# Loads in order of first use, set-up behind the first products, stacked operands in one piece, new orders

## The chip, the core and the metric

The kernel runs on one core of a Trainium2 chip. The metric is the time of one execution on the device in microseconds (us). Engines: PE (TensorE, with PEld for its weight loads), DVE (VectorE), ACT (ScalarE), POOL (GpSimd), SP (the queue that issues the DMAs).

## What is computed

Four layers run over 32 graphs of 256 nodes with 256 features; each is added to its input and normalised. All share one 256x256 adjacency matrix.

```python
x = _layernorm(x + _L0_gnn_ref(x, adj, ...))   # a: q, k, v; 8 heads of 32; masked softmax; out @ Wo
x = _layernorm(x + _L1_gnn_ref(x, adj, ...))   # b: deg * (x @ Wi + b) + adj @ (x @ Wj)
x = _layernorm(x + _L2_gnn_ref(x, adj, ...))   # b: graph attention, one head
x = _layernorm(x + _L3_gnn_ref(x, adj, ...))   # c: 4 graph attention heads; d: one more, feed-forward, norm
```

## The kernel before

**Streams.** The work on a graph is cut into four streams, a to d (the comments above), and each into steps such as `q`, `k`, `v`, `scores` (one per head), `normalise`, `turn` (four 128x128 transpositions on PE), `mix`, `out`. `TABLE` (line 51) gives each step a place on each engine: place % 100 is its rank in the engine's list, place // 100 says how many iterations behind it runs. `order` (line 139) sorts the lists and `run` (line 339) executes them: iteration i does step s of graph i minus its delay. So five graphs are in flight, there are 37 iterations, and what an engine does next is fixed by its list alone. Semaphores guard every hand-over, and an engine that waits holds all that stands behind in its list.

**Attention a.** `aq`, `ak` and `av` multiply with operands split into a high and a low part (12 products of 128x256 each). ACT writes the high part of q and k (`a_qh`, `a_kh`, line 718), DVE the low one (`a_ql`, `a_kl`, line 974). SP then stacks three parts of 32 rows per head into `a_qs` and `a_ks` with 96 rows (`stack`, line 406): twelve DMAs for q, twelve for k, each of 64 KB and SBUF to SBUF. `a_scores` (line 487) of head 0 waits for both stacks; a head is then one product of two tiles. DVE adds the mask (line 988), ACT takes the exponential (736), DVE the reciprocal (1002), POOL divides (1237), PE transposes (437), ACT copies (708). `k` shares its PSUM bank with the transpositions and so comes after the last `turn` of the graph before.

**Set-up.** SP issues all loads at the start: `xT` and `x` of graph 0, nine for set a under one semaphore (the adjacency, Wq, bq, Wk, bk, Wv, Wo, bv, bo), six for b, thirteen for c. DVE waits for all nine of set a (line 875), then makes the float adjacency, the mask `neg`, the degrees and `bv_wide`; PE transposes the adjacency and multiplies `bv_wide` with Wo; DVE adds `bo` (885). ACT copies the high parts of Wq, Wk, Wv, DVE takes the low ones (888). POOL waits for `attn_bias` before its first step and PE for all of it before the first q. After the first `ak` DVE runs `fold_b` (folds of line 900, `deg_bias`, `row_of`, diagonals 919); behind the score steps of graph 0 it folds `u3`, of graph 1 `u5`. POOL makes the low parts of W1 and W3 (1215, 1219) after its first step.

## Time and profile before

| | us |
|---|---|
| median of 3 runs | 1825.69 (1823.37 to 1826.03) |
| the profiled execution | 1825.34 |
| its span in the profile | 1823.6 |
| busy: PE / PEld | 1686.5 / 1473.8 |
| busy: DVE / ACT / POOL | 1488.2 / 1219.5 / 929.8 |

The span is what the profile covers, and the rows below are made on it. PE's busy time is a sum over stages with different limits, so the table of stretches is read first. In the chain of waits each piece starts where what it waited for ended.

### The profile page before, as it was taken

What the parts mean: (1) busy time and instruction counts of PE and PEld (TensorE: products, weight loads), DVE (VectorE), ACT (ScalarE), POOL (GpSimd) and SP (SyncE); (2) the same over time, 40 slices, a digit from 0 to 9 for tenths busy, and PEclk for the clock granted to TensorE, in tenths of its full rate; (3) what the DMA queues carried; (4) which work ended last, traced back from release to release, by engine and by line L of the source; (5) the groups of instructions that cost most, each with busy time, mean ns of one, the idle gap of its engine ahead of it and who ended that gap; (6) DMA issues with size and microseconds to landing.
All of it is one profiled execution on the core that took longest, in us unless ns stands there. A gap on an engine that the chain in (4) does not pass through costs nothing.

```text
span 1823.6 us, 39142 instructions
## 1 busy us (share of the span) xinstructions
PE 1686.5 (92%) x11024; PEld 1473.8 (81%) x11024; DVE 1488.2 (82%) x5056; ACT 1219.5 (67%) x3372; POOL 929.8 (51%) x1647
## 2 busy tenths in 40 slices
PE   2567999999999999999999999999999999998875
PEld 2445888888888888888888888888888889877663
DVE  4435789888888898888888898988888889888763
ACT  2435777777777787777777777777777777764541
POOL 2233555555555555556555555555655555643331
PEclk8668999999999999999999999999999999999996
DMA  6122222221111212221111212222111121200000
GB/s 204 41 47 47 48 47 52 52 48 35 42 40 48 52 46 52 52 52 39 40 41 41 52 46 52 52 52 52 34 40 40 46 52 46 47 13 7 7 6 12
DMA packets 94312, 82.97 MB, mean 46 GB/s; under 512 B 14784, under 2 KB 94016, under 8 KB 94144
## 3 DMA queue, kind: packets, MB, share of 16 engines
q1 hardware_dynamic: 94272, 82.51, 18.4%
q8 instruction: 17, 0.28, 0.1%
q14 instruction: 23, 0.19, 0.0%
HBM read 23.73 MB, written 8.39 MB: 18 GB/s over the span
## 4 chain that ended last, share of the span: by engine, by line
PE 86%; DVE 7%; ACT 2%; issue 2%; SPq 2%; DMA 1%; POOL 0%; DVEq 0%; POOLq 0%; ACTq 0%
PE bk_cm L453 10%; PE bk_cm L532 9%; PE bk_d L444 8%; PE bk_at L437 7%; PE bk_d L633 6%; PE bk_b L444 6%; PE bk_cm L633 6%; PE bk_as L453 5%; PE bk_b L532 5%; PE bk_as L495 4%; PE bk_ao L513 3%; PE bk_ao L444 3%; PE bk_ct L437 3%; PE bk_at L453 3%; PE bk_b L437 1%
## 5 line engine op out<-in xcount | busy, mean ns | idle before, releaser
L1237 POOL TENSOR_SCALAR a_p<-a_p,a_inv 128x256 f32<-128x256 f32 x512 | 256.5, 513 | 296.2 <-DVE a_inv L1002 296.1
L736 ACT ACTIVATE a_p<-a_s,a_max 128x256 f32<-128x256 f32 x512 | 254.7, 502 | 35.9 <-DVE a_max L988 35.9
L988 DVE CUSTOM_DVE_ANT_0 a_s<-bk_as,neg 128x256 f32<-128x256 f32 x512 | 195.7, 419 | 93.6 <-PE bk_as L495 89.1
L1237 POOL TENSOR_SCALAR c_p<-c_p,c_inv 128x256 f32<-128x256 f32 x256 | 144.0, 574 | 243.3 <-DVE c_inv L1108 243.3
L708 ACT ACTIVATE a_pT<-bk_at 128x512 f32<-128x512 f32 x256 | 151.7, 593 | 65.1 <-PE bk_at L437 62.3
L495 PE MATMUL bk_as<-a_ks,a_qs 96*128 96x256 f32 x512 | 133.4, 344 | 48.9 <-DMA a_ks<-a_kl 31.5
L437 PE MATMUL bk_at<-ident,a_p 128*128 128x128 f32 x1024 | 165.0, 285 | 11.2 <-ACT a_pT L708 6.8
L750 ACT ACTIVATE c_p<-c_s,c_nm 128x256 f32<-128x256 f32 x320 | 159.9, 505 | 12.6 <-DVE c_s L1056 7.7
L453 PE MATMUL bk_cm<-c_pT_h,wh_h 128*128 128x256 f32 x512 | 158.7, 310 | 9.9 <-DVE c_hT L1117 8.1
L437 PEld LDWEIGHTS bk_at<-ident,a_p 128*128 128x128 f32 x1024 | 120.1, 144 | 42.5 <-issue 14.3
L1200 POOL TENSOR_TENSOR norm_ve<-norm_mv,eps 128x2 f32<-128x2 f32 x160 | 31.1, 194 | 227.8 <-DVE norm_mv L956 227.8
L453 PE MATMUL bk_cm<-c_pT_l,wh_h 128*128 128x256 f32 x512 | 144.4, 282 | 0.0
L453 PE MATMUL bk_cm<-c_pT_h,wh_l 128*128 128x256 f32 x512 | 144.2, 282 | 0.0
L495 PEld LDWEIGHTS bk_as<-a_ks,a_qs 96*128 96x128 f32 x512 | 92.1, 202 | 61.9 <-issue 34.7
L819 ACT ACTIVATE c_h<-bk_cm 128x258 f32<-128x258 f32 x32 | 12.3, 385 | 183.6 <-PE bk_cm L633 183.6
L1247 POOL TENSOR_SCALAR c_nf<-neg,c_f 128x256 f32<-128x256 f32 x256 | 123.9, 499 | 13.6 <-DVE c_f L1093 13.6
L633 PE MATMUL bk_d<-w,c_hT 128*128 128x258 f32 x512 | 119.0, 385 | 5.5 <-DVE c_hT L1117 5.5
L1202 POOL TENSOR_TENSOR norm_rstd<-norm_ve,minus_half 128x2 f32<-128x2 f32 x160 | 112.1, 701 | 12.5
L633 PE MATMUL bk_cm<-w,c_hT 128*128 128x258 f32 x512 | 116.8, 380 | 0.0
L807 ACT ACTIVATE c_e<-bk_cm 128x512 f32<-128x512 f32 x128 | 75.0, 586 | 62.1 <-PE bk_cm L453 62.1
L1056 DVE SCALAR_TENSOR_TENSOR c_s<-c_s 128x512 f32<-128x512 f32 x160 | 115.5, 722 | 0.0
L633 PEld LDWEIGHTS bk_d<-w,c_hT 128*128 128x128 f32 x512 | 95.9, 192 | 19.9 <-DVE c_hT L1117 6.8
(205 smaller groups left out, 5537.4 us busy)
## 6 DMA issues: line engine op xcount, KB each, us to landing
a_qs<-a_qh SPq DMA_DIRECT2D x256, 64.0 KB, 2.0
a_ks<-a_kh SPq DMA_DIRECT2D x256, 64.0 KB, 2.0
a_xT<-in_xT_dram SPq DMA_DIRECT2D x32, 256.0 KB, 2.9
a_x<-in_x_dram SPq DMA_DIRECT2D x32, 256.0 KB, 2.8
a_qs<-a_ql SPq DMA_DIRECT2D x128, 64.0 KB, 2.0
a_ks<-a_kl SPq DMA_DIRECT2D x128, 64.0 KB, 2.0
out_dram<-c_out SPq DMA_DIRECT2D x32, 256.0 KB, 2.2
c_hT<-in_a_dram SPq DMA_DIRECT2D x1, 1024.0 KB, 8.6
```

Source lines behind the costliest of these rows:

```text
L437: last = pe.transpose(dst[:, c, r * P:(r + 1) * P], src[:, r, c * P:(c + 1) * P], ident[:])
L444: last = pe.matmul(dst[:, m, :], lhsT[:, k, m * P:(m + 1) * P], rhs[:, k, :], start=(k == 0), stop=(k == chunks - 1))
L453: last = pe.matmul(dst[:, m, :], a[:, k, m * P:(m + 1) * P], b[:, k, :], start=(n == 0), stop=(n == 2 * len(pairs) - 1))
L495: last = pe.matmul(bk_as[:, m, :], a_qs[:, h, m * P:(m + 1) * P], a_ks[:, h, :], start=True, stop=True)
L532: last = pe.matmul(flat, a[:, k, m * P:(m + 1) * P], b[:, k, :, :].rearrange("p a b -> p (a b)"), start=(n == 0), stop=(n == 2 * len(pairs ...
L633: last = pe.matmul(flat, c_hT[:, k, m * P:(m + 1) * P], w5[:, k, :], start=(k == 0), stop=(k == HC - 1))
L708: act.activation(dst, src, ACT.Copy).then_inc(done.sem, 1)
L736: last = act.activation(a_p[:, h % 2, m, :], a_s[:, h % 2, m, :], ACT.Exp, bias=a_max[:, h % 2, m:m + 1], scale=-1.0, accum_out=a_sum[:, h ...
L750: last = act.activation(p[:, m, :], s[:, m, :], ACT.Exp, bias=nm[:, m:m + 1], scale=-1.0, accum_out=total[:, m:m + 1])
L988: last = dve.tensor_tensor_reduce(a_s[:, h % 2, m, :], bk_as[:, m, :], neg[:, m, :], -SCALE, HUGE, ALU.add, ALU.min, a_max[:, h % 2, m:m + 1])
L1237: last = pool.tensor_scalar(p[:, m, :], p[:, m, :], inv[:, m:m + 1], 1.0, ALU.mult, ALU.mult)
L1247: last = pool.tensor_scalar(nf[:, m, :], neg[:, m, :], f1(m), 1.0, ALU.add, ALU.mult)
```

## The change

The loads come in the order in which they are used, each with a semaphore for its first user: `xT`; Wq and bq; Wk and bk; Wv; the adjacency, Wo, bv and bo; `x`; set b. Set c is issued after the stacks of graph 0. ACT copies Wq's high part when it is there, those of Wk and Wv after its first `x` step. PE's first q waits for one low weight part, k for two, v for three. The masks (`masks`) and `attn_bias` move behind DVE's first k, the products that they need behind PE's first v (`adj_turn`, in other PSUM banks). The folds of `u3` go to graph 1 and of `u5` to graph 2, W3's high part behind ACT's first `out`, its low part behind POOL's first `b.x`. `a_qs` and `a_ks` are laid out so that the two heads that a DMA writes (h and h + 4) lie side by side: a destination of 2 KB in one piece per partition in place of two of 1 KB. No product is dropped or added; there are still 24 stack DMAs.

`TABLE` is laid out anew. PE's list now reads, from q to the first scores of the same graph: q, turn 6, c.wh 2, turn 7, c.turn 0, d.x, c.scores 2, k, c.wh 3, v, c.turn 1, b.scores, d.ffn1, c.scores 3, mix 1, c.mix 0, c.turn 2, b.turn, scores 0 (ranks 19 to 37 of 56). Before, q stood at rank 26, k at 40 and the scores at the head of the next iteration's list.

```diff
@@ -50,88 +50,88 @@
 TABLE = {
     "a": [
-        ("x", 0, None, None, 3, 0, 3),
-        ("q", 0, 26, 3, 25, None, 0),
-        ("k", 0, 40, 13, 36, None, 1),
-        ("v", 0, 45, None, 41, None, None),
-        ("scores", 0, 100, 27, 101, None, None),
-        ("mix", 0, 122, None, None, 117, 202),
-        ("turn", 7, 137, None, 133, None, None),
-        ("mix", 1, 143, None, None, None, None),
-        ("out", 0, 213, 147, 207, 203, None),
-        ("norm", 0, None, 159, None, None, None),
...
+        ("x", 0, None, None, 2, 4, 2),
+        ("q", 0, 19, 3, 13, None, 0),
+        ("k", 0, 26, 8, 19, None, 1),
+        ("v", 0, 28, None, 26, None, None),
+        ("scores", 0, 37, 16, 30, None, None),
+        ("mix", 0, 111, None, None, 117, 103),
+        ("turn", 7, 122, None, 116, None, None),
+        ("mix", 1, 133, None, None, None, None),
+        ("out", 0, 151, 136, 127, 209, None),
+        ("norm", 0, None, 215, None, None, None),
...
     "b": [
-        ("x", 0, 312, 243, 313, 218, None),
-        ("out", 0, 407, 338, None, 321, None),
...
+        ("x", 0, 253, 239, 244, 222, None),
+        ("out", 0, 347, 331, None, 320, None),
...
     "c": [
-        ("x", 0, 424, 356, 421, None, None),
-        ("f", 0, 427, 358, 424, None, None),
-        ("wh", 0, 428, 402, 426, None, None),
-        ("mix", 0, 452, 425, 449, None, None),
-        ("join", 0, 520, 451, 519, 502, None),
...
+        ("x", 0, 401, 344, 347, None, None),
+        ("f", 0, 406, 347, 351, None, None),
+        ("wh", 0, 407, 351, 401, None, None),
+        ("mix", 0, 434, 417, 428, None, None),
+        ("join", 0, 455, 440, 446, 500, None),
...
     "d": [
-        ("scores", 0, 525, 457, 530, None, None),
-        ("ffn1", 0, 551, None, 547, None, None),
-        ("ffn2", 0, 553, 532, None, 519, None),
...
+        ("scores", 0, 504, 445, 500, None, None),
+        ("ffn1", 0, 531, None, 524, None, None),
+        ("ffn2", 0, 538, 524, None, 518, None),
...
@@ -217,7 +217,7 @@
...
-        a_qs, a_ks = sb("a_qs", [3 * DH, H0, N], F32R), sb("a_ks", [3 * DH, H0, N], F32R)
+        a_qs, a_ks = sb("a_qs", [3 * DH, HG, DC, N], F32R), sb("a_ks", [3 * DH, HG, DC, N], F32R)
...
@@ -282,6 +282,7 @@
         a_loaded, b_loaded, c_loaded = signal("a_loaded"), signal("b_loaded"), signal("c_loaded")
+        wq_loaded, wk_loaded, wv_loaded = signal("wq_loaded"), signal("wk_loaded"), signal("wv_loaded")
...
@@ -374,20 +375,24 @@
         @block.sync
...
-            loads_a = [(adj_i, rows(adj)), (w_raw[0], rows(Wq)), (bqc[:], bq),
-                       (w_raw[1], rows(Wk)), (bkc[:], bk), (w_raw[2], rows(Wv)),
-                       (wo[:], rows(Wo)), (bvc[:], bv), (bor, wide(bo))]
+            loads_a = [(adj_i, rows(adj)), (wo[:], rows(Wo)), (bvc[:], bv), (bor, wide(bo))]
...
-            sp.dma_start(a_xT[:], graph_rows(xT, 0)).then_inc(xT_loaded.sem, 16)
-            sp.dma_start(a_x[:], graph_rows(x, 0)).then_inc(x_loaded.sem, 16)
-            for sig, loads in ((a_loaded, loads_a), (b_loaded, loads_b), (c_loaded, loads_c)):
+            def load(sig, loads):
                 for dst, src in loads:
                     sp.dma_start(dst, src).then_inc(sig.sem, 16)
...
+            load(xT_loaded, [(a_xT[:], graph_rows(xT, 0))])
+            load(wq_loaded, [(w_raw[0], rows(Wq)), (bqc[:], bq)])
+            load(wk_loaded, [(w_raw[1], rows(Wk)), (bkc[:], bk)])
+            load(wv_loaded, [(w_raw[2], rows(Wv))])
+            load(a_loaded, loads_a)
+            load(x_loaded, [(a_x[:], graph_rows(x, 0))])
+            load(b_loaded, loads_b)
...
@@ -409,10 +414,18 @@
                     sp.wait_ge(low_set.sem, low_set.at(g))
...
-                            sp.dma_start(dst[r * DH:(r + 1) * DH, j:H0:HG, :].bitcast(F32),
+                            sp.dma_start(dst[r * DH:(r + 1) * DH, j, :, :].bitcast(F32),
                                          part[j * DH:(j + 1) * DH, :, :].bitcast(F32)).then_inc(stacked.sem, 16)
...
+            def stack_first(stack_keys):
...
+                def step(g, k):
+                    stack_keys(g, k)
+                    if isinstance(g, int) and g == 0:
+                        load(c_loaded, loads_c)
+                return step
...
@@ -420,12 +433,12 @@
             run(sp, SYNC, {
                 ("a", "q"): stack(a_qs, (a_qh, a_ql, a_qh), ql_set, q_stacked),
-                ("a", "k"): stack(a_ks, (a_kh, a_kh, a_kl), kl_set, k_stacked),
+                ("a", "k"): stack_first(stack(a_ks, (a_kh, a_kh, a_kl), kl_set, k_stacked)),
...
-        LOADED = {"a": 9 * 16, "b": 6 * 16, "c": (H3 + 9) * 16}
+        LOADED = {"a": 4 * 16, "b": 6 * 16, "c": (H3 + 9) * 16}
...
@@ -457,18 +470,17 @@
...
             pe.wait_ge(ident_set.sem, 1)
-            pe.wait_ge(adjf_set.sem, 1)
-            turn(bk_at, adj_f).then_inc(adjT_in.sem, 1)
-            pe.wait_ge(bvw_set.sem, 1)
-            for k in range(DC):
-                last = pe.matmul(bk_as[:, 0, :], bv_wide[:, k, :], wo[:, k, :], start=(k == 0), stop=(k == DC - 1))
-            last.then_inc(ab_in.sem, 1)
-            pe.wait_ge(a_loaded.sem, LOADED["a"])
-            pe.wait_ge(adjT_set.sem, 1)
-            pe.wait_ge(ab_set.sem, 1)
-            pe.wait_ge(w_low_set.sem, 3)
             pe.wait_ge(consts_set.sem, 2)
+            def adj_turn():
...
+                pe.wait_ge(adjf_set.sem, 1)
+                turn(bk_b, adj_f).then_inc(adjT_in.sem, 1)
+                pe.wait_ge(bvw_set.sem, 1)
+                pe.wait_ge(a_loaded.sem, LOADED["a"])
+                for k in range(DC):
+                    last = pe.matmul(bk_cm[:, 0, :], bv_wide[:, k, :], wo[:, k, :], start=(k == 0), stop=(k == DC - 1))
+                last.then_inc(ab_in.sem, 1)
...
@@ -492,7 +504,7 @@
...
-                    last = pe.matmul(bk_as[:, m, :], a_qs[:, h, m * P:(m + 1) * P], a_ks[:, h, :],
+                    last = pe.matmul(bk_as[:, m, :], a_qs[:, h % HG, h // HG, m * P:(m + 1) * P], a_ks[:, h % HG, h // HG, :],
...
@@ -668,15 +680,20 @@
...
+            def av_first(g, k):
+                once(av, (w_low_set, 3))(g, k)
+                if isinstance(g, int) and g == 0:
+                    adj_turn()
...
             def bx_first(g, k):
                 bx(g, k)
                 if isinstance(g, int) and g == 0:
...
             run(pe, PE, {
-                ("a", "q"): aq, ("a", "k"): ak, ("a", "v"): av, ("a", "scores"): a_scores,
+                ("a", "q"): once(aq, (w_low_set, 1)), ("a", "k"): once(ak, (w_low_set, 2)), ("a", "v"): av_first, ("a", "scores"): a_scores,
...
-                ("b", "x"): once(bx_first, (b_loaded, LOADED["b"]), (u2_set, 1)), ("b", "z"): once(b_z, (w1_low_set, 1)), ("b", "near"): b_near_,
+                ("b", "x"): once(bx_first, (b_loaded, LOADED["b"]), (u2_set, 1), (adjT_set, 1)), ("b", "z"): once(b_z, (w1_low_set, 1)), ("b", "near"): b_near_,
...
@@ -690,12 +707,19 @@
         @block.scalar
...
-            act.wait_ge(adjT_in.sem, 1)
-            act.activation(adjT[:], bk_at[:], ACT.Copy).then_inc(adjT_set.sem, 1)
-            act.wait_ge(a_loaded.sem, LOADED["a"])
-            act.wait_ge(ident_set.sem, 1)
-            for w_h, w in zip((wq_h, wk_h, wv_h), w_raw):
-                act.activation(w_h[:], w, ACT.Copy).then_inc(w_high_set.sem, 1)
+            act.wait_ge(wq_loaded.sem, 2 * 16)
+            act.activation(wq_h[:], w_raw[0], ACT.Copy).then_inc(w_high_set.sem, 1)
...
+            def wkv_high():
+                act.wait_ge(wk_loaded.sem, 2 * 16)
+                act.activation(wk_h[:], w_raw[1], ACT.Copy).then_inc(w_high_set.sem, 1)
+                act.wait_ge(wv_loaded.sem, 16)
+                act.activation(wv_h[:], w_raw[2], ACT.Copy).then_inc(w_high_set.sem, 1)
...
+            def adjT_copy():
+                act.wait_ge(ident_set.sem, 1)
+                act.wait_ge(adjT_in.sem, 1)
+                act.activation(adjT[:], bk_b[:], ACT.Copy).then_inc(adjT_set.sem, 1)
...
@@ -855,8 +879,8 @@
...
             run(act, SCALAR, {
-                ("a", "x"): ax, ("a", "q"): aq, ("a", "k"): ak, ("a", "v"): after(av, w1_high, w3_high),
-                ("a", "scores"): a_scores, ("a", "turn"): a_turn, ("a", "out"): a_out,
+                ("a", "x"): after(ax, wkv_high), ("a", "q"): aq, ("a", "k"): ak, ("a", "v"): after(av, w1_high, adjT_copy),
+                ("a", "scores"): a_scores, ("a", "turn"): a_turn, ("a", "out"): after(a_out, w3_high),
                 ("b", "x"): after(bx, u2_copy), ("b", "z"): b_z, ("b", "f"): bf, ("b", "scores"): b_scores, ("b", "turn"): b_turn,
...
@@ -872,23 +896,23 @@
...
-            dve.wait_ge(a_loaded.sem, LOADED["a"])
...
-            dve.tensor_tensor(attn_bias[:], bk_as[:, 0, :], bor, ALU.add).then_inc(ab_set.sem, 1)
             for n, (w_h, w_l) in enumerate(((wq_h, wq_l), (wk_h, wk_l), (wv_h, wv_l))):
...
-            dve.wait_ge(neg_set.sem, 2)
...
+            def masks():
+                dve.wait_ge(a_loaded.sem, LOADED["a"])
+                dve.tensor_copy(adj_f[:], adj_i).then_inc(adjf_set.sem, 1)
+                dve.wait_ge(consts_set.sem, 2)
+                for k in range(DC):
+                    last = dve.tensor_scalar(bv_wide[:, k, :], ones[:], bvc[:, k:k + 1], None, ALU.mult)
+                last.then_inc(bvw_set.sem, 1)
+                dve.wait_ge(adjf_set.sem, 1)
+                dve.tensor_scalar(neg[:], adj_f[:], 0.0, MASKED, ALU.is_equal, ALU.mult).then_inc(neg_set.sem, 1)
+                dve.tensor_reduce(deg[:], adj_f[:], AX_X, ALU.add).then_inc(neg_set.sem, 1)
+                dve.wait_ge(neg_set.sem, 2)
+                dve.wait_ge(ident_set.sem, 1)
...
@@ -913,6 +937,8 @@
...
                 written[0] += H3 + 2
+                dve.wait_ge(ab_in.sem, 1)
+                dve.tensor_tensor(attn_bias[:], bk_cm[:, 0, :], bor, ALU.add).then_inc(ab_set.sem, 1)
...
@@ -992,9 +1018,9 @@
             def a_scores_first(g, h):
                 a_scores(g, h)
-                if isinstance(g, int) and g == 0:
+                if isinstance(g, int) and g == 1:
                     fold_u3(h // DC, h % DC)
-                if isinstance(g, int) and g == 1:
+                if isinstance(g, int) and g == 2:
                     fold_u5(h)
...
@@ -1172,7 +1198,7 @@
...
             run(dve, DVE, {
-                ("a", "q"): aq, ("a", "k"): after(ak, fold_b), ("a", "scores"): a_scores_first, ("a", "normalise"): a_normalise,
+                ("a", "q"): aq, ("a", "k"): after(ak, masks, fold_b), ("a", "scores"): a_scores_first, ("a", "normalise"): a_normalise,
...
@@ -1202,31 +1228,34 @@
...
-            pool.wait_ge(ab_set.sem, 1)
...
-            def w_low():
...
             def ax_first(g, k):
                 ax(g, k)
                 if isinstance(g, int) and g == 0:
-                    w_low()
+                    pool.wait_ge(w1_high_set.sem, 1)
+                    for t in range(2):
+                        last = pool.tensor_tensor(w1_l[:, :, t, :], w1_raw[t], w1_h[:, :, t, :].bitcast(F32), ALU.subtract)
+                    last.then_inc(w1_low_set.sem, 1)
...
+            def bx_first(g, k):
...
+                if isinstance(g, int) and g == 0:
+                    pool.wait_ge(db_set.sem, 1)
+                bx(g, k)
+                if isinstance(g, int) and g == 0:
+                    pool.wait_ge(w3_high_set.sem, 1)
+                    for h in range(H3):
+                        last = pool.tensor_tensor(w3_l[:, :, h, :], w3_raw[h], w3_h[:, :, h, :].bitcast(F32), ALU.subtract)
+                    last.then_inc(w3_low_set.sem, 1)
             def a_mix(g, h):
...
+                if isinstance(g, int) and g == 0:
+                    pool.wait_ge(ab_set.sem, 1)
                 pool.wait_ge(x_loaded.sem, x_loaded.at(g))
...
@@ -1296,7 +1325,7 @@
             run(pool, POOL, {
                 ("a", "x"): ax_first, ("a", "mix"): a_mix, ("a", "normalise"): a_normalise, ("a", "out"): power(n0),
-                ("b", "x"): once(bx, db_set, 1), ("b", "near"): power(n1), ("b", "f"): bf, ("b", "out"): power(n2),
+                ("b", "x"): bx_first, ("b", "near"): power(n1), ("b", "f"): bf, ("b", "out"): power(n2),
...
```

## Rows read from the trace of the kernel before

**Rows 1.** The page's first line.
```profile
span 1823.6 us, 39142 instructions
```

**Rows 2.** Stretches: from:to, length, busy PE, PEld, DVE, ACT, POOL; clock, DMA share.
```profile
0.00:40.73 40.73, 9.70 (x45) 8.10 (x45) 17.23 (x33) 9.34 (x17) 10.00 (x16) 0.87 0.76 223
40.73:81.57 40.84, 22.75 (x116) 16.81 (x117) 17.37 (x79) 15.50 (x46) 9.07 (x17) 0.63 0.20 46
...
163.58:207.00 43.42, 37.66 (x237) 30.70 (x237) 32.55 (x122) 27.43 (x80) 23.00 (x41) 0.93 0.21 49
...
1531.00:1581.90 50.90, 50.90 (x347) 45.19 (x345) 45.30 (x156) 37.71 (x107) 28.82 (x51) 1.00 0.18 41
1581.90:1823.60 241.70, 190.73 (x1055) 157.85 (x1053) 165.04 (x492) 112.83 (x290) 86.23 (x155) 0.94 0.03 9
```

**Rows 3.** The chain of waits, 0 to 330: start us, length us, what.
```profile
5.82 5.43 DMA c_pT<-in_bo_dram
...
15.82 1.64 POOL a_xT_l L1209
...
18.92 2.92 PE bk_as L453 x12
21.86 0.85 ACT a_qh L718 x2
22.84 0.89 DVE a_ql L974 x2
...
38.61 2.03 DMA a_ks<-a_kl
...
67.29 2.92 PE bk_at L453 x12
```

**Rows 4.** DMA issues from 0 to 60: KB each, us to landing.
```profile
bqc<-in_bq_dram SPq DMA_DIRECT2D x1, 1.0 KB, 3.6
```

**Rows 5.** Timeline of the start: start us, length us, engine, line, what.
```profile
4.80 0.47 SPq L390 DMA_DIRECT2D wo<-in_WoT_dram  x1
5.31 0.47 SPq L390 DMA_DIRECT2D bvc<-in_bv_dram  x1
...
25.50 0.41 DVE L900 CUSTOM_DVE_ANT_0 c_pT<-w,c_s 128x256 f32<-128x256 f32 x1
...
29.88 4.94 DVE L911 TENSOR_SCALAR row_of<-ones,ident 128x128 fp32r<-128x128 f32 x4
...
32.26 2.48 POOL L1219 TENSOR_TENSOR w_l<-c_p,w_h 128x512 fp32r<-128x512 f32 x2
...
35.20 0.88 DVE L919 TENSOR_SCALAR c_o<-ident,u 128x128 f32<-128x128 f32 x4
```

**Rows 6.** Instructions on `a_ks`: ns min/median/max, first and last start.
```profile
L412 SPq DMA_DIRECT2D a_ks<-a_kh x256: 585/597/629, 31.6 to 1575.0; - x128
...
DMA to landing us min/median/max: 2.0/2.0/2.5
```

**Rows 7.** Instructions on `a_x`, same columns.
```profile
L397 SPq DMA_DIRECT2D a_x<-in_x_dram x31: 388/389/587, 123.3 to 1604.4; - x31
```

**Rows 8.** Timeline of SP in a steady period.
```profile
812.23 2.51 SPq L412 DMA_DIRECT2D a_ks<-a_kl  x4
```

**Rows 9.** The chain of waits in a steady period.
```profile
803.89 1.42 PE bk_at L453 x12
...
810.17 1.40 PE bk_cm L532 x6
...
812.45 0.44 PE bk_ct L437 x4
...
816.16 1.73 PE bk_d L444 x8
...
818.76 0.24 PE bk_as L495 x2
...
841.31 1.00 PE bk_ao L513 x16
```

More of the change, by code:

```diff
@@ new lines @@
+        ("scores", 3, 46, 27, 41, None, None),
+        ("normalise", 2, None, 30, None, 19, None),
+        ("turn", 1, 48, None, 40, None, None),
+        ("scores", 4, 49, 32, 45, None, None),
+        ("normalise", 3, None, 33, None, 21, None),
+        ("turn", 2, 52, None, 43, None, None),
+        ("scores", 5, 54, 38, 50, None, None),
+        ("normalise", 4, None, 41, None, 101, None),
+        ("turn", 3, 100, None, 48, None, None),
+        ("scores", 6, 102, 43, 103, None, None),
+        ("normalise", 5, None, 46, None, 103, None),
@@ L96 @@
-        ("mix", 0, 403, None, 404, None, None),
-        ("out", 0, 407, 338, None, 321, None),
-        ("norm2", 0, None, 352, None, None, None),
+        ("x", 0, 253, 239, 244, 222, None),
+        ("z", 0, 303, 248, 249, None, None),
+        ("z", 1, 312, 254, 305, None, None),
+        ("near", 0, 317, 300, None, 308, None),
+        ("norm1", 0, None, 305, None, None, None),
+        ("x2", 0, None, None, None, None, None),
+        ("f", 0, None, 307, 321, 311, None),
+        ("scores", 0, 330, 311, 325, None, None),
@@ new lines @@
+        ("wh", 1, 415, 358, 408, None, None),
+        ("wh", 2, 421, 404, 415, None, None),
+        ("wh", 3, 427, 410, 420, None, None),
+        ("scores", 0, 410, 352, 407, None, None),
+        ("scores", 1, 414, 355, 411, None, None),
+        ("normalise", 0, None, 356, None, 406, None),
+        ("scores", 2, 425, 409, 423, None, None),
+        ("normalise", 1, None, 401, None, 410, None),
+        ("turn", 0, 423, 406, 417, None, None),
+        ("scores", 3, 432, 414, 431, None, None),
@@ L1209, in ax @@
                 pool.tensor_tensor(a_xT_l[:], a_xT[:], a_xT_h[:].bitcast(F32), ALU.subtract).then_inc(xT_low_set.sem, 1)
-            def w_low():
-                pool.wait_ge(w1_high_set.sem, 1)
-                for t in range(2):
-                    last = pool.tensor_tensor(w1_l[:, :, t, :], w1_raw[t], w1_h[:, :, t, :].bitcast(F32), ALU.subtract)
-                last.then_inc(w1_low_set.sem, 1)
-                pool.wait_ge(w3_high_set.sem, 1)
-                for h in range(H3):
-                    last = pool.tensor_tensor(w3_l[:, :, h, :], w3_raw[h], w3_h[:, :, h, :].bitcast(F32), ALU.subtract)
-                last.then_inc(w3_low_set.sem, 1)
             def ax_first(g, k):
```

91 lines of the change are left out of this document (28 added, 63 removed).

## The prediction, made before the changed kernel was run

> **What bounds the kernel now.** The first view to read is the table of stretches, cut where TensorE starts the first score product of a graph; I call these marks S0, S1 and so on to S31. The profiled span is 1823.6 us [rows 1]; the profiled execution took 1825.34 us and the median of the three runs is 1825.69 us, so a sum made on the span gets 2 us added. In the stretch from 1531.0 to 1581.9 PE is busy for 50.90 of 50.90 us at the full clock [rows 2]. From S4 at 207.0 to S31 at 1581.9 there are 27 intervals, 50.92 us on average. So in three quarters of the time TensorE never waits, and the new orders can't shorten it: no product is dropped or made smaller. What they can do there is put a wait in.
>
> The rest is the start (40.7 us to S0, PE busy 9.7), four filling intervals (S0 to S4, 166.3 us; the first is 40.8 us with 22.8 us of PE, the last 43.4 with 37.7) and the drain after S31 (241.7 us, PE busy 190.7) [rows 2]. That is where time can be saved.
>
> The chain of waits says how the start runs: the last load that everybody waits for, `bo`, lands at 11.25; the set-up, then GpSimd's `a_xT_l` (until 17.46), then the first q product at 18.92, `a_qh` and `a_ql`, then 24 stack DMAs on SP, the last issued at 38.61 and landed 2.03 us later [rows 3]. A filling interval ends on the k product (67.29, 2.92 us at the low clock), its two copies, twelve k DMAs and the landing [rows 3].
>
> **Loads and set-up.** q now waits for the loads of `xT`, `Wq` and `bq` alone, which are the first three on SP. `bq` is issued at about 1.8 and took 3.6 us to land [rows 4], so 5.4. ScalarE makes `wq_h` and `a_xT_h` (about 0.6 each, an estimate from the 0.85 of `a_qh`, which is written in two halves), GpSimd `a_xT_l` in 1.64, and q starts near 8.2; the q product ends 2.92 later at 11.1, `a_ql` at 13.0 [rows 3]. Before that was 23.7: 10.7 us are won. Wk and Wv are issued by 3.8, so they are there when k (11.1) and v (14.0) want them. SP has issued the 17 loads that still stand first (0.5 us apart) by 9.3 and is free at 13.0; the big loads of set c, which stood ahead, now stand behind the 24 stack DMAs, where only the next `xT` is queued behind them, and that isn't needed for 20 us.
>
> DVE's set-up moves behind `a_kl` (about 15.8). Its masks wait for the four loads of set a, of which `bo` is issued at 5.3 and, with the 5.43 of its row, lands at 10.7 [rows 3]; that wait stands behind q's and k's work on DVE, so nobody is held. Masks and bias scaling are four short kinds, an estimate of 2 us; then come the folds, which took 10.6 us from 25.50 to 36.08 [rows 5]. In them four `row_of` writes took 4.94 us while GpSimd ran its low parts [rows 5]; only `w1_l` is left beside them now. Were the slow ones as fast as the 128x128 writes just behind them (0.88 for four), it would be some 5 us less. So DVE is ready for its first scores between 23 and 29. On TensorE the transposed adjacency and the bias product (3 us) come after v and before S0, in time that waits for DMAs. Their cost is nothing while S0 is later than 20.
>
> The folds for `u3` and `u5` go to the second and third graph. In the fill each stands in the round trip from DVE's scores to the next score product, as before. GpSimd's `w3_l` (two rows of 2.5 us [rows 5]) goes from the start, where it was hidden, between two normalisations of the third graph: 0 to 5 us, I take 3.
>
> **The stack DMAs** carry the case. Now each writes two pieces of 1 KB per partition that lie 4 KB apart; afterwards one of 2 KB. Its issue on SP took 597 ns, in the middle of 585 to 629, and 2.0 us to land [rows 6]; a load of `a_x` took 389 ns [rows 7], though it moves four times the bytes. Issues follow 0.04 us apart: in the steady part four of them take 2.51 us [rows 8]. So one costs 0.637 now. The bounds after the change are 0.637 (nothing changes) and 0.42 (as the load, whose SBUF side is already one run per partition). I take 0.42, since the strided SBUF side is what sets the stack DMA apart from every other DMA here; but 32 partitions and SBUF on both sides set it apart too, and the change leaves those alone.
>
> The Trainium skill's page "Perfetto Trace Analysis", section "What 'DMA-bound' means", says that where the issuing queue is solid, large descriptors are what matter. By it the sum would be as mine. Its page "DMA: Bandwidth & Descriptors", section "Anatomy of one DMA — SWDGE (gpsimd) path", says, for the other issuing path, that many descriptors can be emitted before their number costs anything. By it the issue stays at 0.637, which is the rival below. At the start the load of `Wo` (256 pieces) and that of `bv` (128 pieces of 8 bytes) both took 0.47 us to issue [rows 5], which agrees with the second.
>
> What hangs on this, at 0.42: S0. From 13.0, the 24th issue starts at 22.7, lands at 24.8; DVE's first scores at 25.9 or when its set-up ends, I take 26.5, against about 41.7 (the score product of 40.7 and its read-out, an estimate of 1.0): **15 us won** (13 to 16). Fill: the twelve k DMAs take 2.6 us less, on the path of S1, S2 and S3; at S4 other streams end at the same time: **8 us won**, less 3 for `w3_l`: 5. The last filling interval gets 1.7 us less PE work: 2 won.
>
> **The steady part.** The new order has fewer products between q and the scores that use it. On PE stand between q and the first scores (places 19 and 37 of the new list): seven transpositions and the spread of `b.scores` (0.44 each, 3.5), two `wh` (1.40 each, 2.8), k, v and the first c mix (1.42 each, 4.3), `d.ffn1` (1.73), the second a mix (1.00) and two small products of c's scores (half of the 0.24 of a's scores each) [rows 9]: in all **13.6 us**. What must happen in that time: from the end of q to SP's first issue 1.9 (21.84 to 23.75, the rows of `a_qh` and `a_ql` [rows 3]), 23 issues, 2.0 to land, 0.1 to start. At 0.42 it is 13.7: a wait of 0.1 us per period. By the k path: k ends 8.9 us before the scores; two copies 1.8 to 2.8 (DVE has a fold of `b.f` ahead of it), eleven issues 4.6, landing 2.1: 8.5 to 9.5, a wait up to 0.6. I take 0.2, over 27 periods **5 us lost**. Before, k ended at 805.3, the last issue started at 814.1 and landed at 816.1, and the scores came at 818.76 [rows 8, 9]: 2.6 us of slack, which the new order spends.
>
> Behind the waiting score product stands all of PE, so every period grows by the whole wait.
>
> The drain has no q and no stack; from a graph's scores to its end there are 281 places in PE's order instead of 277. I take it as unchanged, 5 us either way.
>
> The sum: 1823.6 - 15 - 5 - 2 + 5 = 1806.6, and with the 2 us outside the span **1808.5 us**.
>
> **The rivals.**
> (1) *The issue stays at 0.637.* S0 comes at 29.9 (DVE 30.9), 11 us won; the fill wins nothing and pays 3. But the need between q and scores is 1.9 + 14.7 + 2.1 = 18.7 against 13.6: 5.1 us of wait in each of 27 periods, 138 us. 1825.7 - 11 + 3 + 138 = **1956 us**. For it: the 597 ns belong to this very transfer, and [rows 5] show no price on the number of pieces. Against it: no DMA with one run in SBUF took 0.6. It decides from a cost of 0.45 per issue on: there the wait is 0.8 us and eats the 22 us won elsewhere.
> (2) *The issue falls half way,* to 0.46 to 0.53, as loads in the start queue (0.47 and a gap [rows 5]): 0.51 gives 2.2 us per period, 58 in all, with 17 won: **1867 us**, from 1835 to 1880.
> (3) *The stack keeps pace, but the denser order costs on another engine.* DVE is busy for 45.3 of 50.9 us [rows 2]; a `a_kl` that comes 0.7 us late in each period costs 0.6 us of PE each, 16 in all: **1824 us**, from 1818 to 1835.
> (4) The start doesn't become shorter, since DVE's set-up (29 at the latest) now ends it: 2.5 us less won, inside the range of the forecast.
>
> **Numbers.** Forecast (1791 to 1818): 0.57. Rival 1: 0.17. Rival 2: 0.13. Rival 3: 0.13. The forecast's own range comes from the start (3 us), `w3_l` (2 and 3), the drain (5) and a wait of 0 to 0.5 (5 below, 8 above). The range for 8 in 10 leaves out rival 1 and a little at the low end: 1788 to 1880. A difference of 0.2% (3.7 us) is about what runs can tell from none. Faster by more: the forecast and a third of rival 3, 0.61; within: 0.06; slower: rivals 1 and 2 and a quarter of rival 3, 0.33.
>
> **What would show it.** First, the issue row of `a_qs` and `a_ks`: 0.38 to 0.4 by the forecast, 0.6 by rival 1. Second, the stretches: PE busy for the whole period of 50.9 or 51.1 by the forecast; a period of 56 with a wait of the first score product for `a_ks` by rival 1. Third, q's first product near 8 us, S0 near 25 and S4 near 186. Fourth, in rival 3 the wait of the score product stands beside an `a_kl` that started late. The forecast is wrong if the period moves by more than 0.8 us, since nothing else is multiplied by 27.

## The result, and the profile after

The changed kernel takes 2012.14 us (median of 4 runs, 2011.48 to 2013.25) against 1825.54 us for the kernel before in the same session (1823.37 to 1826.03). The ratio is 1.1025, 95% interval 1.1012 to 1.1039: 10% slower, where 1808.5 us and faster had been forecast.

The first line of the page, and the stretches between the marks S0 (29.00), S1 to S5, two periods of the repeating part, and the drain behind S31 (columns as in [rows 2], with GB/s last):

```profile
span 2009.7 us, 39088 instructions
```

```profile
0.00:29.00 29.00, 7.92 (x44) 7.12 (x45) 12.59 (x33) 7.49 (x13) 4.86 (x12) 0.81 0.61 164
29.00:69.47 40.47, 21.34 (x117) 16.25 (x117) 9.21 (x44) 18.29 (x51) 8.71 (x17) 0.63 0.51 153
...
159.44:207.90 48.46, 37.96 (x237) 31.19 (x237) 32.71 (x122) 27.86 (x80) 22.84 (x41) 0.89 0.18 44
207.90:267.30 59.40, 52.89 (x337) 46.44 (x337) 40.44 (x140) 38.13 (x105) 26.64 (x47) 0.90 0.16 37
1020.90:1078.90 58.00, 53.12 (x345) 46.62 (x346) 46.26 (x155) 37.92 (x105) 28.44 (x51) 0.95 0.17 41
1078.90:1137.00 58.10, 53.29 (x345) 46.69 (x345) 46.28 (x155) 37.92 (x105) 28.44 (x51) 0.96 0.16 40
1775.30:2009.70 234.40, 194.40 (x1060) 162.02 (x1060) 163.16 (x492) 112.82 (x288) 84.61 (x155) 0.93 0.03 9
```

Beside [rows 2] one sees where the 186.1 us of span came from. The start is 11.7 us shorter (29.0 for 40.7). S0 to S4 takes 178.9 us for 166.3: 12.6 lost. S4 to S31 takes 1567.4 us for 1374.9: 192.5 lost, since the period is 58.0 us on average (57.8 and 58.2 in turn) in place of 50.9 and TensorE, busy for all of it before, now stands for 4.9 us in each, with a mean granted clock of 0.95 where it had 1.00. The drain is 7.3 us shorter. -11.7 + 12.6 + 192.5 - 7.3 = 186.1.

The issue of a stacked part, which the forecast hung on (instructions on `a_ks` between 500 and 1600; it answers to [rows 6]):

```profile
L417 SPq DMA_DIRECT2D a_ks<-a_kh x152: 588/590/600, 547.7 to 1596.5; - x152
L417 SPq DMA_DIRECT2D a_ks<-a_kl x76: 590/591/592, 552.8 to 1599.1; - x76
...
DMA to landing us min/median/max: 2.0/2.0/2.1
```

590 ns, where 597 had been measured before and 380 to 400 were expected. SyncE's timeline in a repeating period (start, length, what) shows 24 of them back to back:

```profile
1004.31 2.43 SPq L417 DMA_DIRECT2D a_qs<-a_qh  x4
1006.78 2.49 SPq L417 DMA_DIRECT2D a_qs<-a_ql  x4
1009.31 2.50 SPq L417 DMA_DIRECT2D a_qs<-a_qh  x4
1011.85 5.02 SPq L417 DMA_DIRECT2D a_ks<-a_kh  x8
1016.91 2.49 SPq L417 DMA_DIRECT2D a_ks<-a_kl  x4
```

and the chain of waits runs into it (start, length, what):

```profile
1015.39 0.44 PE bk_ct L450 x4
1015.83 0.44 PE bk_b L450 x4
1016.27 4.64 issue
1020.91 0.47 PE bk_as L507 x2
1021.38 3.05 PE bk_d L457 x8
1024.43 0.43 PE bk_as L507 x2
1024.86 1.56 PE bk_cm L466 x12
1026.42 0.24 PE bk_as L507 x2
```

TensorE is through at 1016.27 and its first score product starts at 1020.91: the last part starts its issue at 1018.8 and lands 2.0 us later. The view says "issue", but what it waits for is `k_stacked`. Look also at what stands behind the wait. Eight products of `bk_d` took 1.73 us before [rows 9] and take 3.05 here; a score pair takes 0.47 and 0.43, then 0.24 again. The stretches show why (the wait, and the time at the low clock):

```profile
1016.27:1020.91 4.64, 0.00 (x1) 0.03 (x1) 0.41 (x2) 0.91 (x2) 0.00 (x0) 1.00 0.48 103
1021.63:1025.04 3.41, 3.41 (x11) 2.84 (x10) 1.34 (x5) 2.55 (x9) 0.00 (x0) 0.50 0.08 26
```

After the wait TensorE runs for 3.41 us at a granted clock of 0.50, which is 1.2 GHz, and that is not in the "wait" column. The waits of TensorE from S5 to S31 (in all, times, longest):

```profile
PE bk_as L507 <- issue: 121.8, 26, 5.5
PE bk_ct L599 <- DVE x3T_l L1108: 4.6, 26, 0.2
```

26 waits of 4.7 us are 121.8 of the 184.7 us that S5 to S31 grew by. The experiments look for the rest too.

### The profile page after: what moved, and what is told of

It is laid out like the page before. It is cut to its first block, busy times and chain, and to the rows that moved or that the text cites. A ratio compares the mean times of both kernels' runs of the same rounds, so it can differ in the third digit from the quotient of the medians.

```text
span 2009.7 us, 39088 instructions
## 1 busy us (share of the span) xinstructions
PE 1749.4 (87%) x11024; PEld 1515.6 (75%) x11024; DVE 1509.4 (75%) x5056; ACT 1226.0 (61%) x3372; POOL 918.3 (46%) x1647
## 4 chain that ended last, share of the span: by engine, by line
PE 81%; issue 9%; DVE 5%; SPq 2%; ACT 2%; POOL 1%; DMA 1%; DVEq 0%; POOLq 0%; ACTq 0%
PE bk_d L457 10%; PE bk_cm L466 9%; PE bk_cm L544 8%; PE bk_d L645 6%; PE bk_cm L645 6%; PE bk_b L457 5%; PE bk_at L450 5%; PE bk_b L544 4%; PE bk_as L466 4%; PE bk_as L507 4%; PE bk_ao L525 3%; PE bk_ao L457 3%; PE bk_ct L450 3%; SPq L417 2%; PE bk_at L466 2%
## 5 line engine op out<-in xcount | busy, mean ns | idle before, releaser
L1266 POOL TENSOR_SCALAR a_p<-a_p,a_inv 128x256 f32<-128x256 f32 x512 | 266.0, 532 | 499.2 <-DVE a_inv L1028 499.2
L507 PE MATMUL bk_as<-a_ks,a_qs 96*128 96x256 f32 x512 | 142.9, 365 | 186.5 <-issue 145.5
L1266 POOL TENSOR_SCALAR c_p<-c_p,c_inv 128x256 f32<-128x256 f32 x256 | 119.3, 478 | 132.5 <-DVE c_inv L1134 132.5
L450 PEld LDWEIGHTS bk_at<-ident,a_p 128*128 128x128 f32 x1024 | 129.9, 145 | 41.6 <-ACT a_pT L732 13.1
L466 PE MATMUL bk_cm<-c_pT_h,wh_h 128*128 128x256 f32 x512 | 153.7, 300 | 4.5 <-DVE c_hT L1143 4.5
L1228 POOL TENSOR_TENSOR norm_rstd<-norm_ve,minus_half 128x2 f32<-128x2 f32 x160 | 112.4, 702 | 12.5
L466 PEld LDWEIGHTS bk_cm<-c_pT_h,wh_h 128*128 128x128 f32 x512 | 100.1, 196 | 19.6 <-issue 11.9
```

The costliest lines, as they stand in the source:

```text
L450: last = pe.transpose(dst[:, c, r * P:(r + 1) * P], src[:, r, c * P:(c + 1) * P], ident[:])
L466: last = pe.matmul(dst[:, m, :], a[:, k, m * P:(m + 1) * P], b[:, k, :], start=(n == 0), stop=(n == 2 * len(pairs) - 1))
L507: last = pe.matmul(bk_as[:, m, :], a_qs[:, h % HG, h // HG, m * P:(m + 1) * P], a_ks[:, h % HG, h // HG, :], start=True, stop=True)
L1266: last = pool.tensor_scalar(p[:, m, :], p[:, m, :], inv[:, m:m + 1], 1.0, ALU.mult, ALU.mult)
```

## The experiments

All are edits of the changed kernel unless said otherwise. "The period" is the distance of two marks in the repeating part.

### Which part of the change costs it

**The new orders alone, in the kernel before** (its table replaced, nothing else).

> The kernel before with the new orders and nothing else of the change. Theory (the loss comes from the new orders, which put 13.6 us of TensorE work between the query product and the first scores where 24 issues of 0.6 us need some 18.5 us): the period is 58.1 to 58.4 us as in the changed kernel, and with the old start 2010 to 2035 us. Rival (the loss needs the moved set-up or the other layout): 1825 to 1900 us.

Measured: 2027.1 us (2025.79 to 2027.68), ratio 1.1122 [1.1104, 1.114]. One period, from mark to mark:

```profile
1031.43:1089.53 58.10, 52.98 (x344) 46.49 (x345) 46.37 (x155) 37.93 (x105) 28.55 (x51) 0.97 0.17 41
```

The same period of 58.0 to 58.1 us without the moved set-up and without the new layout. The table alone makes the loss.

**The old orders, all else as changed.**

```diff
-TABLE = { ... the new places ... }
+TABLE = { ... the places of before ... }
```

> The changed kernel with the table of orders of before: new load order, moved set-up and one-piece stacks stay. Theory (SP's 24 issues stand between q and its scores, and only the new orders leave too little PE work there): the steady period is 50.9 us again, the first q product starts near 7.6 and S0 near 29 us, so the time is that of before less 11 to 13 us, 1812 to 1816. Rival (the moved set-up gives its gain back in the fill, above all W3's low part on GpSimd): S0 at 29 but S4 no earlier than before less 5, 1819 to 1824. Rival (the layout or the moved loads slow the steady part): a period above 51.5, over 1840.

Measured: 1830.45 us (1829.95 to 1834.51), ratio 1.0038 [1.0025, 1.0051]. The period is 50.9 us with TensorE busy throughout, but this is 5.6 us above the kernel before though S0 comes at 29.05, 11.7 us earlier. None of the three expectations has that time; the second comes nearest, as the gain is given back in the fill, though by another wait than the low part of W3 that it names. The first filling interval gives it all back:

```profile
29.05:81.29 52.24, 23.64 (x116) 17.32 (x117) 9.29 (x44) 15.39 (x46) 8.68 (x17) 0.60 0.39 119
```

52.24 us for 40.84 in [rows 2], with one wait of TensorE of 12.7 us for GpSimd's normalising. GpSimd waits there for VectorE, and VectorE for ScalarE, which stands in front of the second graph's `a_xT_h`:

```profile
45.18 0.63 ACT L732 ACTIVATE a_xT_h<-a_xT 128x512 fp32r<-128x512 f32 x1 [13.23 <-DMA a_xT<-in_xT_dram]
```

In the old orders ScalarE's rank for it (3, place 3) lies between the first score step of the first graph (rank 1, place 101) and the second (rank 6, place 106), so seven of the eight heads stand behind it. SyncE's timeline shows when its input is asked for:

```profile
27.52 1.13 SPq L387 DMA_DIRECT2D c_s<-in_W_dram  x2
...
37.20 0.43 SPq L387 DMA_DIRECT2D betar<-in_beta_dram  x1
37.67 0.55 SPq L409 DMA_DIRECT2D a_xT<-in_xT_dram  x1
```

The thirteen loads of set c stand ahead of the next `a_xT`; it lands at 45.1. (In the new table six of ScalarE's score steps come in the iteration before, so that only two stand behind it, and in the changed kernel ScalarE waits for the same transfer for 1.6 us.)

**The old orders, with set c behind the next `a_xT`.** (The diff leaves out the table.)

```diff
...
-                        load(c_loaded, loads_c)
...
                 sp.dma_start(a_xT[:], graph_rows(xT, g + 1)).then_inc(xT_loaded.sem, 16)
+                if isinstance(g, int) and g == 0:
+                    load(c_loaded, loads_c)
```

> The changed kernel with the old orders, and the thirteen loads of the third layer issued behind the load of the second graph's transposed rows instead of ahead of it. Theory: with the old orders GpSimd's share of the second graph's rows stands ahead of the first graph's normalising, so that the first filling interval waited for a transfer queued behind these loads (issued at 37 us, 10 us later than it could be); they go, 1816 to 1824 us against 1830.5 for the old orders alone, at last below the kernel before. Rival (the interval ends on another wait, or the later loads hold up the third layer): 1828 to 1834 us.

Measured: 1818.62 us (1815.19 to 1819.18), ratio 0.9959 [0.9945, 0.9972]. `a_xT` is issued at 27.01, and the interval shrinks from 52.24 to

```profile
28.54:68.31 39.77, 22.67 (x117) 16.75 (x117) 9.21 (x44) 15.50 (x46) 8.69 (x17) 0.63 0.53 156
```

The expectation had the transfer right and the engine wrong: it was ScalarE that held the graph up, not GpSimd, whose `a_xT_l` came at 52.3. The new load order, the moved set-up and the one-piece layout together are a gain of 0.4%, once the loads moved with them don't stand in the way of the second graph.

**The old layout of the stack** (two pieces of 1 KB on the side written), with the new orders.

```diff
...
-                            sp.dma_start(dst[r * DH:(r + 1) * DH, j, :, :].bitcast(F32),
+                            sp.dma_start(dst[r * DH:(r + 1) * DH, j:H0:HG, :].bitcast(F32),
...
```

> The changed kernel with the stacked operands laid out as before, two pieces of 1 KB a partition on the side written. Theory (the piece layout does next to nothing: an issue 0.597 us in two pieces against 0.591 us): 24 x 0.006 = 0.15 us a period, 4 us in all, 2010 to 2020 us. Rival (the one-piece layout did save, hidden by something else): 2030 us or more.

Measured: 2017.93 us (2017.09 to 2018.32), ratio 1.107 [1.1052, 1.1088]. The issue row reads

```profile
L417 SPq DMA_DIRECT2D a_ks<-a_kh x152: 594/597/607, 550.0 to 1599.1; - x152
```

The one-piece layout is worth 7 ns an issue. The whole is 6 us longer (8 by the two ratios); in the traces 1.4 of 6.4 us lie between S0 and S4, 1.6 between S4 and S31 and 3.4 in the drain, where nothing is stacked, so the issues make at most half of it and the rest stays open.

### Is it the wait for 24 issues, and what does it cost besides its length

**Each head waits for its own parts.** All 24 issues and the new orders stay.

```diff
-                    for r, part in enumerate(parts):
-                        for j in range(HG):
+                    for j in range(HG):
+                        for r, part in enumerate(parts):
-                            ... .then_inc(stacked.sem, 16)
+                            ... .then_inc(stacked[j].sem, 16)
...
+                if h < HG:
+                    pe.wait_ge(stacked[h].sem, stacked[h].at(g))
                 if h == 0:
-                    pe.wait_ge(q_stacked.sem, q_stacked.at(g))
-                    pe.wait_ge(k_stacked.sem, k_stacked.at(g))
```

(To have enough semaphores, Wk and Wv share one, and so do two set-up signals of VectorE.)

> The changed kernel, all its 24 issues of stacked parts kept and its orders too, but the parts are issued head group by head group and each of the first four score products waits for its own six parts alone. Theory (the excess is the wait of the score products for the last of 24 issues at 0.59 us, plus the low clock behind it): the parts of the first head are issued 9 issues, 9 x 0.63 = 5.7 us, earlier, and the wait was 4.7 us; each later head needs three issues (1.9 us) more and its product comes over 2 us later. So TensorE has no wait in the repeating stretch, its period is 51.3 us (the kernel with twenty products in the wait: 59.9 us less the 8.64 us that these took), the filling intervals lose some 5 us each, and the whole takes 1805 to 1825 us. Rival (the new orders themselves make the work longer, as in the kernel with two parts, 53.8 us a period without any wait): 1865 to 1885 us. Rival (the later heads now wait in turn): 1830 to 1860 us, with waits at the second to fourth head.

Measured: 1807.12 us (1802.16 to 1810.67), ratio 0.9908 [0.9892, 0.9923]: 205 us less than the changed kernel and below the kernel before. Its start, S4 to S5, the 26 periods behind it, and the drain:

```profile
0.00:23.27 23.27, 8.10 (x44) 7.48 (x45) 11.95 (x33) 7.49 (x13) 4.89 (x12) 0.91 0.65 179
...
185.59:236.59 51.00, 49.53 (x337) 43.70 (x337) 40.35 (x141) 38.14 (x106) 26.64 (x47) 1.00 0.18 43
236.59:1569.53 1332.94, 1328.30 (x8948) 1175.14 (x8946) 1206.40 (x4031) 982.58 (x2731) 739.40 (x1326) 1.00 0.18 46
1569.53:1800.35 230.82, 190.56 (x1063) 159.06 (x1061) 164.11 (x494) 113.76 (x290) 84.49 (x155) 0.94 0.04 11
```

1332.94 / 26 = 51.27 us a period, clock 1.00. SyncE works as long as before; only the last three of its issues now hold up the fourth head instead of the first. S0 comes at 23.3 and S0 to S4 takes 162.3 us, where the changed kernel has 29.0 and 178.9: the same wait sat in the start and the fill, 22 us of it.

**Sixteen issues, products of 96 rows.** The third part of each stack is written for the first graph alone, so later graphs are scored with that graph's third part.

```diff
...
                     for r, part in enumerate(parts):
+                        if r == 2 and not first:
+                            continue
...
```

> The changed kernel with the third part of each stack written for the first graph alone (so from the second graph on, the low halves of the keys and the second use of the queries' high halves are those of the first graph, and the output is not the reference's). Score products keep their 96 rows; 16 issues a graph in place of 24. Theory: 8 issues less are 8 x 0.63 = 5.1 us, the wait of 4.7 us goes, period 51.3 us, 1808 to 1830 us; then the 53.8 us of the kernel with two parts came from its products over 64 rows, not from the orders. Rival (the orders cost it): period 53.8 us, 1865 to 1885 us.

Measured: 1807.99 us (1805.59 to 1809.88), ratio 0.9902 [0.9886, 0.9917], period 51.3. Fewer issues under the old wait do what finer waits do.

**Two parts in place of three** (the third left out of the products too, so the low halves of the keys are missing from the scores), run before that one:

```diff
-                ("a", "q"): stack(a_qs, (a_qh, a_ql, a_qh), ql_set, q_stacked),
+                ("a", "q"): stack(a_qs, (a_qh, a_ql), ql_set, q_stacked),
...
-                    last = pe.matmul(bk_as[:, m, :], a_qs[:, h % HG, ...
+                    last = pe.matmul(bk_as[:, m, :], a_qs[0:2 * DH, h % HG, ...
```

> The changed kernel with two of the three stacked parts: 8 DMAs for q and 8 for k in place of 12 and 12, and 64 rows in the score products in place of 96 (the cross terms with the third part are left out). Theory (the number of issues on SP makes the wait): the need between the end of q and its scores falls from 18.7 to 1.9 + 15 x 0.635 + 2.1 = 13.5 us, PE has 13.6 us of work there, so the wait is 0 to 0.5 us and the period 50.9 to 51.4; 1800 to 1815 in all. Rival (the new lists cost on other engines, about 2.5 of the 7.2 us per period): the period stays at 53 or above, over 1855.

Measured: 1877.73 us (1877.40, 1878.07), ratio 1.0289 [1.0272, 1.0307]. No wait of TensorE is left from 500 to 1600, and yet the period is 53.8 us. This looked like the orders costing 2.9 us by themselves. The kernel with sixteen issues has the same orders and as many issues, and 51.3. What differs shows in the chain of this one:

```profile
1049.90 0.43 PE bk_as L507 x2
1050.33 1.92 PE bk_d L457 x8
```

and at the same place in the one with 96 rows:

```profile
1010.53 0.24 PE bk_as L512 x2
1010.77 1.73 PE bk_d L460 x8
```

A score pair over 64 rows takes 0.19 us more, and so does the group behind it. Eight pairs at up to 0.38 us cover the 2.5 us between the periods. The experiment had made its own cost, and its time fitted the rival of the expectation for another reason than the one named there.

**Twenty, then ten, products in the wait** (the diff is that with twenty). They are f32 products of constants into a bank that the scores overwrite.

```diff
...
+                    pe.wait_ge(v_set.sem, v_set.at(g))
+                    for n in range(20):
+                        pe.matmul(bk_as[:, 0, :], wo[:, 0, 0:P], wo[:, 1, :], start=True, stop=True)
                     pe.wait_ge(q_stacked.sem, q_stacked.at(g))
...
```

> The changed kernel with twenty 128x256 products (4.3 us at the full clock, results overwritten) put ahead of the wait for the stacks, so that PE works while it would wait. Theory (the granted clock falls to its low level after each wait of 4.6 us, and this makes some 2 us of the 7.2 per period): TensorE's clock stays at 1.0 in the steady part, and the period falls from 58.0 to 55.6 to 56.2, 1945 to 1965 in all, although PE does more. Rival (the new lists cost 2 us elsewhere, the clock is a bystander): 58 us or more, 2010 to 2030.

Measured: 2062.91 us (2061.14, 2064.69), ratio 1.1304 [1.1284, 1.1324], clock 1.00 in the repeating part and no wait for the stack there, but longer by 51 us where 47 to 67 less were expected. The chain has the reason why it was slower still:

```profile
1040.27 8.64 PE bk_as L503 x40
```

Each f32 product is two instructions, so twenty took 8.64 us where the wait had been 4.64. It gives two numbers all the same. Without them the period of 59.9 us would be 51.26, which the kernel with finer waits then measured. And so the mean wait of 4.69 leaves 58.00 - 51.27 - 4.69 = 2.0 us a period, for which the slow stretch behind the wait is the only candidate that the trace shows. Hence ten:

> The changed kernel with ten f32 products of constants (20 instructions of 0.216 us, 4.3 us) in front of the wait for the stacked parts, in the idle stretch of 4.6 to 4.9 us; results unchanged. Theory (the low clock behind the wait costs some 2 us a period): the products keep the clock at the full level, the issues end when they did, and the period falls from 58.05 to 51.3 + 4.7 = 56.0 us, in all 1945 to 1970 us: more work, less time. Rival (the stretch behind the wait is longer for another reason): 2005 to 2015 us, or more.

Measured: 1963.93 us (1961.87 to 1967.35), ratio 1.0763 [1.0747, 1.078].

```profile
1055.17:1111.38 56.21, 55.67 (x364) 48.93 (x365) 46.46 (x155) 37.82 (x105) 28.55 (x51) 1.00 0.17 42
```

The period is 56.2 us at a clock of 1.00. Four us of useless work in each wait make the kernel 48 us faster, since the work behind it then runs at 2.4 GHz. By this run the low clock costs 58.0 - 56.2 = 1.8 us for each wait of 4.7.

**ScalarE issues the first part of each stack** (8 of the 24).

```diff
...
+                        if r == 0:
+                            continue
...
+                for j in range(HG):
+                    act.dma_start(dst[0:DH, j, :, :].bitcast(F32), ...).then_inc(stacked.sem, 16)
...
```

> The changed kernel, its orders too, with the first part of each stack (4 DMAs of q, 4 of k) issued by ScalarE's queue right after it has written that part; SP keeps 16. Nothing is left out. Theory: as with two parts, the need is 13.5 us against 13.6 of PE work, the period 50.9 to 51.5 and the time 1800 to 1820, if ScalarE can spare 8 x 0.6 = 4.8 us (it is busy for 38 of 58). Rival (issues of two queues get in each other's way, so that only their sum counts): the need stays at 18.7 and the time near 2010.

Measured: 1948.93 us (1947.73 to 1953.58), ratio 1.0686 [1.0669, 1.0704]. The Trainium skill ("Perfetto Trace Analysis", "DMA Optimizations") says that balancing DMAs over the engines that can issue them may help when their generation is the bottleneck. Here it does, by 63 us, but only in part: the wait for the stack is gone, and two waits for ScalarE stand in its place, since an issue takes 0.61 us of ScalarE's time too. The copy that TensorE waits for is held up by the four issues ahead of it.

```profile
PE bk_at L452 <- ACT a_pT L734: 46.9, 20, 2.4
PE bk_b L564 <- ACT b_diag L799: 28.0, 20, 1.4
```

```profile
1134.96 2.45 ACTq L750 DMA_DIRECT2D a_qs<-a_qh  x4
1137.51 0.60 ACT L734 ACTIVATE a_pT<-bk_at 128x512 f32<-128x512 f32 x1 [2.58 <-issue]
```

### What an issue costs, and a version below both

**Nine kinds of transfer, issued by SyncE behind the last store.**

```diff
...
+            kinds = [[(a_ks[0:32, j], a_qh[0:32]) ...], [(wh_h[0:32, :, j], a_qh[0:32]) ...], ...]
+            for n, kind in enumerate(kinds):
+                for dst, src in kind:
+                    sp.dma_start(dst, src).then_inc(stored.sem, 16)
+                sp.wait_ge(stored.sem, stored.at(G - 1) + 64 * (n + 1))
```

> The changed kernel, computation whole, with nine groups of four transfers issued by SyncE behind the last store (time added at the end; only the duration of each issue is read): SBUF to SBUF, 32 partitions of 2 KB, in one piece and in two pieces on the side written; DRAM to SBUF, 32 partitions; both sources with 128 partitions, with 8 partitions, and with 32 partitions of 64 bytes. The stacked issues took 0.59 us in one piece and 0.60 us in two, where 0.42 us had been taken from rows of loads. Theory (the issue's price hangs on where the source lies, not on pieces or bytes): all SBUF sources 0.55 to 0.65 us at any number of partitions, DRAM sources 0.38 to 0.50 us. Rival (the price goes by pieces): 8 partitions 0.40 us, 128 partitions over 1 us. Rival (every issue behind another costs 0.59 us, since the queue takes them at that pace): no difference between sources beyond the first of a group.

SyncE's timeline, four issues of a kind with the gaps between them (0.04 us each): one piece, two pieces, DRAM; 128 partitions from SBUF and from DRAM (one of the later issues each); 8 partitions from both; 64 bytes a partition from both.

```profile
2010.69 2.41 SPq L454 DMA_DIRECT2D a_ks<-a_qh  x4
2014.52 2.60 SPq L454 DMA_DIRECT2D wh_h<-a_qh  x4
2018.53 1.77 SPq L454 DMA_DIRECT2D a_pT<-in_xT_dram  x4
...
2022.37 0.60 SPq L454 DMA_DIRECT2D wk_h<-a_qh  x1
...
2026.62 0.47 SPq L454 DMA_DIRECT2D a_v<-in_xT_dram  x1
...
2031.85 2.88 SPq L454 DMA_DIRECT2D a_ks<-a_qh  x4
2036.08 1.34 SPq L454 DMA_DIRECT2D a_pT<-in_xT_dram  x4
2038.72 2.49 SPq L454 DMA_DIRECT2D wh_l<-a_qh  x4
2042.34 1.72 SPq L454 DMA_DIRECT2D a_pT<-in_xT_dram  x4
```

Behind another issue, every transfer from SBUF to SBUF costs 0.59 us or more, whether it is 64 bytes or 2 KB a partition, one piece or two, 32 partitions or 128; those from DRAM cost 0.30 to 0.47. The first of a kind, issued after a pause, can be cheaper (0.51 and 0.55 us for 32 and 128 partitions from SBUF, 0.36 and 0.39 from DRAM). Pieces and bytes change 0.01 us. With 8 partitions both expectations miss: 0.62 to 0.80 from SBUF, 0.30 from DRAM.

The theory names the source, but all nine kinds write to SBUF. The kernel's own store goes the other way, from SBUF to DRAM, with 128 partitions and after a pause (changed kernel):

```profile
L432 SPq DMA_DIRECT2D out_dram<-c_out x32: 372/405/411, 293.2 to 2007.2; - x32
```

It costs 0.405 us, like a load (0.39) and unlike the 0.55 of SBUF to SBUF. So the dearer issue is that of a transfer with both ends in SBUF, and not of every one that reads SBUF.

**The old orders with both repairs** (set c behind the next `a_xT`, and waits by head).

> The changed kernel with the old orders, the third layer's loads behind the second graph's transposed rows, and the parts issued and waited for head by head. Theory (with the old orders no stacked part is waited for in the repeating stretch, 50.9 us, but in each filling interval it is): 3 to 5 us less in each of three or four filling intervals than the 1818.6 us of the kernel without the last edit, 1800 to 1812 us. Rival (the filling intervals end on softmax steps instead): 1815 to 1820 us.

Measured: 1806.16 us (1804.48 to 1808.07), ratio 0.9911 [0.9897, 0.9925]. S4 comes at 186.2, the period is 50.9, the drain 241.4. It equals the new orders with finer waits: those pay 0.37 us a period (0.2 of it the wait for `x3T_l`) and get it back in a drain of 230.8 us. Both beat the kernel before by 0.9%.

## Why the prediction was wrong

**The failed step** is "I take 0.42, since the strided SBUF side is what sets the stack DMA apart". The row of the very instruction said 0.597; it was replaced by the row of a load from DRAM on the strength of one difference, and the two other differences were named and waved through. Measured: 0.590 in one piece, 0.597 in two, 0.59 to 0.61 from SBUF to SBUF with 32 or 128 partitions, 0.43 for the same 32 partitions from DRAM. Of the two differences that the prediction named and the change left alone, it is SBUF on both sides; the DMAs with one run in SBUF that it held against rival 1 all had DRAM at one end. So the need between q and its scores stayed above the 13.6 us of work there, and the wait of 4.7 us stood in each of 27 periods where 0.2 had been forecast.

This also speaks against the rule of the Trainium skill cited there ("Perfetto Trace Analysis", "What 'DMA-bound' means"), that large descriptors matter where the issuing queue is solid: doubling them from 1 to 2 KB gave 7 ns of 597.

**Rival 1 was the case, but its price was too low.** It said 13.6 us of TensorE's work against a need of 18.7, a wait of 5.1; the wait was 4.6 to 4.7, and in that the counting of places held. It said a period of 56.0 and 1956 us. Missing were the low clock behind each wait, 1.8 us by the ten products and 2.0 by what is left of the period, and 0.37 us for the orders themselves (the kernel with finer waits), less the 0.4 that the wait was shorter. From S4 to S31 that makes 1567.4 - (1374.9 + 138) = 54.5 us. The fill was to pay 3 us and paid 12.6; the drain gave 7.3. 1956 + 54.5 + 9.6 - 7.3 - 0.7 (the start) = 2012.

**That the kernels with finer waits or sixteen issues take 1807 and 1808 us, the forecast's 1808.5, is in part luck.** Against the forecast's terms, the profile of the one with finer waits has the start 17.5 us shorter (15 forecast), S0 to S4 4.0 shorter (7), S4 to S31 9.0 longer (5) and the drain 10.8 shorter (nothing).

**The start** went as said for rival 1: q at 7.58 (8.2), its first issue at 12.30 (13.0), S0 at 29.0 (29.9). VectorE's set-up ended at 22.45, half a microsecond below the range of 23 to 29: it began at 14.0 in place of 15.8, and the four slow `row_of` writes fell from 4.94 us to 1.10. Rival 4 did not arise.

**The fill** was wrong in sign. S3 to S4 took 48.5 us, not less than 43.4. With finer waits S0 to S4 takes 162.3 us, so 16.5 of the 178.9 are the same wait for the stack. How much `w3_l` and the folds of `u3` and `u5` cost inside the rest was not measured apart.

**That loads of set c may stand behind the stack at no cost** ("only the next `xT` is queued behind them, and that isn't needed for 20 us") was not tested with the new table, whose first filling interval took 40.5 us as before and where ScalarE waited 1.6 us for that transfer. In the kernel with finer waits, which needs it earlier, ScalarE waits 7.3 us for it. With the old table the loads cost 12.5 us, shown by moving them.

**The drain** "unchanged, 5 us either way" was 7.3 us shorter; since the three kernels with the old orders drain in 240.7 to 242.7, and the old kernel with the new orders in 237.9, it is the orders that do it, though their place count rose.

**Rival 2** (an issue half way down) did not arise. **Rival 3** is there in small: TensorE waits 0.2 us for `x3T_l` once a period.

## What to carry to other kernels

The price of an instruction that is multiplied by hundreds is read from the row of that same instruction, and a change of it is believed only where a row exists with everything else equal; here it mattered that both ends lie in SBUF, and the pieces did not. Before an order is packed more tightly, add up the serial queue that feeds its tightest wait, and let each consumer wait for its own part instead of the whole batch. Price a new wait on TensorE in a stretch at full clock at more than its length: here 4.7 us cost 6.5 to 6.7.
